# Quantised values as int32 in one ScalarE pass, another order of two ranges, and stores issued by ScalarE

### What is the reference?

```python
def act_qdq(x, bits=16):
    qmax = 2 ** bits - 1
    mn = jnp.minimum(jnp.min(x), 0.0)
    mx = jnp.maximum(jnp.max(x), 0.0)
    scale = jnp.maximum((mx - mn) / qmax, 1e-12)
    zp = jnp.clip(jnp.round(-mn / scale), 0, qmax)
    q = jnp.clip(jnp.round(x / scale) + zp, 0, qmax)
    return (q - zp) * scale
...
xq = act_qdq(x)                                  # range X; x is the convolution's output
up = act_qdq(einsum('bsh,ih->bsi', xq, wu))      # range U
gate = act_qdq(einsum('bsh,ih->bsi', xq, wg))    # range G
sig = fixed_qdq(sigmoid(gate), 1 / 65536)
gate = act_qdq(gate * sig)                       # range S
o = act_qdq(gate * up)                           # range O
return einsum('bsi,hi->bsh', o, wd)
```

### What was edited?

ScalarE scales a value and writes it rounded as int32, without adding the zero point; the scale is limited to keep both ends of the range inside. The subtraction passes go. x is laid out by the convolution's eviction in the order in which it is used. The quantisation of the sigmoid moves from ScalarE to VectorE in all tiles. The gated range (S) is begun ahead of up's (U), and the gate factor is formed ahead of up's factor in the first product. ScalarE issues the stores of the spilled products. The diagonal matmuls are made ready during up. The down projection starts on the high halves and waits for the low ones later.

```diff
-            def known_range(which, n, k=None, negated=()):
+            def range_begin(which, n):
 ...
+            def range_end(which, k=None, negated=()):
 ...
-                ch.then(V.tensor_scalar(par(which, ZP), r[:, 1:2], par(which, INV), MAGIC, ALU.mult, ALU.add))
-                ch.then(V.tensor_scalar(par(which, ZP), par(which, ZP), MAGIC, None, ALU.subtract))
+                ch.then(V.tensor_scalar(zero_point, r[:, 1:2], par(which, INV), None, ALU.mult))
+                ch(V.tensor_scalar(limit[:, 0:1], zero_point, -1.0, QMAX + 0.5, ALU.mult, ALU.add))
+                ch(V.tensor_scalar(limit[:, 1:2], zero_point, 0.5, None, ALU.add))
 ...
+                ch.then(V.scalar_tensor_tensor(limit, limit, BELOW, recip, ALU.mult, ALU.mult))
+                ch.then(V.tensor_scalar(par(which, INV), par(which, INV), limit[:, 0:1], limit[:, 1:2], ALU.min, ALU.min))
 ...
             def x_halves(c, s):
-                V.tensor_scalar(hi, by_row(xq[:, s]), par(X, ZP), VDN, ALU.subtract, ALU.mult).then_inc(xq_hi, 1)
+                V.tensor_scalar(hi, xi[:, s], VDN, None, ALU.mult).then_inc(xq_hi, 1)
-                V.tensor_scalar(xv[:, s], xq[:, s], par(X, ZP), VDN, ALU.subtract, ALU.mult).then_inc(xq_v, 1)
-                V.tensor_tensor(lo, by_row(xv[:, s]), hi, ALU.subtract).then_inc(xq_lo, 1)
+                V.scalar_tensor_tensor(lo, xi[:, s], VDN, hi, ALU.mult, ALU.subtract).then_inc(xq_lo, 1)
 ...
-            def gated(m, half, beside=None, quantise=False):
+            def gated(m, half, beside=None):
-                V.tensor_scalar(nv[:, half], gq, -1.0, par(G, ZP), ALU.mult, ALU.add).then_inc(s_nv, 1)
 ...
-                if quantise:
-                    dve.wait_ge(s_sig, n + 1)
-                    V.tensor_scalar(sq, sig, SIG_ONE, None, ALU.mult).then_inc(s_sq, 1)
+                dve.wait_ge(s_sig, n + 1)
+                V.tensor_scalar(sq, sig, SIG_ONE, None, ALU.mult).then_inc(s_sq, 1)
-                V.tensor_tensor_reduce(nv[:, half], nv[:, half], sq, 1.0, st2[:, 0:1], ALU.mult, ALU.max,
+                V.tensor_tensor_reduce(nv[:, half], ni[:, half], sq, 1.0, st2[:, 0:1], ALU.mult, ALU.max,
 ...
             def product(k, half, dst):
-                V.tensor_scalar(vg, qg[:, half], par(S, ZP), None, ALU.subtract).then_inc(s_vg2, 1)
-                V.tensor_tensor_reduce(dst, vg, vu[half], 1.0, st2[:, 1:2], ALU.mult, ALU.max,
+                V.tensor_tensor_reduce(dst, vg[:, half], vu[:, half], 1.0, st2[:, 1:2], ALU.mult, ALU.max,
 ...
-            d_integer(0, 0)
-            for t in range(KT):
-                ch.then(V.tensor_scalar(dgS[:, :], ident, dS[:, t:t + 1], None, ALU.mult))
-                dve.sem_inc(s_dg, 1)
-                dve.wait_ge(s_row, t + 1)
+            dve.wait_ge(s_row, KT)
             ch.then(V.tensor_scalar(rowv[:, :], bank[7][:, :], par(O, SC), 1.0 / (WUP * VDN), ALU.mult, ALU.mult))
+            d_low(0, 0)
 ...
             def factors(k, half, gate, up):
-                A.activation(qu[:, half], up, ACT.Identity, bias=par(U, ZP), scale=par(U, INV)).then_inc(s_q2u, 1)
-                A.activation(qg[:, half], gate, ACT.Identity, bias=par(S, ZP), scale=par(S, NINV)).then_inc(s_q2g, 1)
-                A.activation(vu[half], qu[:, half], ACT.Identity, bias=par(U, NZP)).then_inc(s_vu2, 1)
+                m = k - 3
+                if 0 <= m < SPILLED:
+                    act.dma_start(od_v[:, m, half * HALF:(half + 1) * HALF], prod[:, half]).then_inc(s_pos[half], 16)
+                up_factor(half, up)
+                gate_factor(half, gate)
 ...
             def down(c, s):
-                pe.wait_ge(s_dlo, c + 1)
+                pe.wait_ge(s_dhi, c + 1)
 ...
-                        for vh, wh in ((0, 0), (0, 1), (1, 0)):
+                        for wh in range(2):
+                            T.matmul(dst, hd[:, s, m * DC + t * P:m * DC + (t + 1) * P], wdT[:, m, wh],
+                                     start=(m == 0 and wh == 0), stop=False)
+                    pe.wait_ge(s_dlo, c + 1)
+                    for m in range(MT):
+                        first = CH + m * DC + t * P
+                        last = T.matmul(dst, hd[:, s, first:first + P], wdT[:, m, 0], start=False, stop=(m == MT - 1))
```

More of the change, by code:

```diff
@@ L47 @@
 NB = H // BLK
-MAGIC = 1.5 * 2.0 ** 23
+SMALL = 1e-30
+BELOW = 1.0 - 2.0 ** -21
 QMAX = 65535.0
@@ L307, in build @@
         nv = at(O_WG, [2, HALF], F32)
+        ni = at(O_WG, [2, HALF], I32)
         R_OFF = O_B
@@ L316, in build @@
         prod = kept[:, 0].rearrange("p (a b) -> p a b", a=2)
[L317 to L321, removed]
+        vg = at(O_A + 32 * KB, [2, HALF], I32)
+        vu = at(O_A + 48 * KB, [2, HALF], I32)
         o = O_A
@@ L347, in build @@
         rS = sb("rS", [P, 2, 1], F32)
-        dgS = sb("dgS", [P, P], F32)
-        st_hi = sb("st_hi", [P, 2 * MT], F32)
-        st_lo = sb("st_lo", [P, 2 * MT], F32)
+        st_hi = sb("st_hi", [P, 2 * MT + 1], F32)
+        st_lo = sb("st_lo", [P, 2 * MT + 1], F32)
         st = sb("st", [P, 5, 2], F32)
@@ L355, in build @@
         vmq = sb("vmq", [P, 2], U16)
+        vmi = sb("vmi", [P, 1], I32)
         st2 = sb("st2", [P, 2], F32)
@@ L358, in build @@
         bank = [ctx.enter_context(nc.psum_tensor(f"bank{i}", [P, 512], F32)) for i in range(8)]
-        X, G, U, S, O = range(5)
-        SC, INV, ZP, NSC, NINV, NZP = 0, 1, 2, 3, 4, 12
+        X, G, S, U, O = range(5)
+        SC, INV, ZP, NSC, NINV = range(5)
         def par(which, col):
@@ L653, in _ @@
             for half in range(2):
-                sp.wait_ge(s_q2g, 1 + half)
+                sp.wait_ge(s_q2u, 1 + half)
                 load_factor(ud_v, 1, half, uin, s_pin)
@@ L664, in _ @@
                     load_factors(tile_of(k), half, *place)
-                if k - 4 < SPILLED:
-                    for half in range(2):
-                        store_product(k - 4, half)
             sp.wait_ge(s_po, (SPILLED + 2) * 2 + 3)
@@ L946, in known_range @@
                 dve.sem_inc(s_st, 1)
+            def range_end(which, k=None, negated=()):
                 dve.wait_ge(s_red, which + 1)
-                r = rg[:, which, 5:7]
+                ends, r, limit, recip = red[:, which, :], rg[:, which, 5:7], rg[:, which, 12:14], rg[:, which, 14:16]
                 d, q, e, f, n_ = (rg[:, which, 7 + j:8 + j] for j in range(5))
-                ch.then(V.tensor_scalar(r, red[:, which, :], 0.0, 1.0 if k is None else k, ALU.max, ALU.mult))
+                zero_point = par(which, ZP).bitcast(I32)
+                ch(V.tensor_scalar(recip, ends, SMALL, None, ALU.max))
+                ch.then(V.tensor_scalar(r, ends, 0.0, 1.0 if k is None else k, ALU.max, ALU.mult))
+                ch(V.reciprocal(recip, recip))
                 ch.then(V.tensor_tensor(d, r[:, 0:1], r[:, 1:2], ALU.add))
@@ L964, in known_range @@
                     ch.then(V.tensor_scalar(par(which, dst), par(which, src), -1.0, None, ALU.mult))
-            known_range(X, STEPS + 1)
-            ch.then(V.tensor_scalar(gS[:, :], gS[:, :], par(X, SC), 1.0 / (WUP * VDN), ALU.mult, ALU.mult))
+            range_begin(X, STEPS + 1)
+            range_end(X)
             dve.sem_inc(s_par, 1)
+            V.tensor_scalar(gS[:, :], gS[:, :], par(X, SC), 1.0 / (WUP * VDN), ALU.mult, ALU.mult).then_inc(s_gsc, 1)
             def x_halves(c, s):
-                cols = slice(c * NC, (c + 1) * NC)
-                hi, lo = (xT[:, KT * h:KT * (h + 1), cols].rearrange("p r (q o) -> p q r o", o=CHAN) for h in range(2))
-                by_row = lambda v: v.rearrange("p (q r o) -> p q r o", r=KT, o=CHAN)
+                hi, lo = (xT[:, KT * h:KT * (h + 1), c * NC:(c + 1) * NC] for h in range(2))
@@ L1015, in _ @@
             dve.wait_ge(g_rd, MT)
-            known_range(G, 2 * MT, negated=((NSC, SC),))
+            range_begin(G, 2 * MT)
+            range_end(G, negated=((NSC, SC), (NINV, INV)))
             dve.sem_inc(s_par, 1)
-            dve.wait_ge(s_vma, 1)
-            V.tensor_scalar(vm[:, 0:1], vmq[:, 0:1], -1.0, par(G, ZP), ALU.mult, ALU.add).then_inc(s_vm, 1)
             dve.wait_ge(s_vma, 2)
             ch.then(V.tensor_scalar(vmq[:, 1:2], vm[:, 1:2], SIG_ONE, None, ALU.mult))
-            ch.then(V.tensor_tensor(vm[:, 2:3], vm[:, 0:1], vmq[:, 1:2], ALU.mult))
+            ch.then(V.tensor_tensor(vm[:, 2:3], vmi[:, :], vmq[:, 1:2], ALU.mult))
             ch.then(V.tensor_scalar(st[:, S, 0:1], vm[:, 2:3], -1.0, None, ALU.mult))
-            def gated(m, half, beside=None, quantise=False):
+            def gated(m, half, beside=None):
                 n = m * 2 + half
-                dve.wait_ge(s_gq, n + 1)
-                dve.wait_ge(s_pst[half], m * 16 + 16)
-                V.tensor_scalar(nv[:, half], gq, -1.0, par(G, ZP), ALU.mult, ALU.add).then_inc(s_nv, 1)
                 if beside is not None:
@@ L1048, in _ @@
                     units(MT - 1)
[L1049 to L1057, removed]
```

(104 more changed lines are left out.)

69 lines of the change are left out of this document (23 added, 46 removed).

### Where does the old version spend its time?

The page is one execution under the profiler, slowest core; times in us unless marked ns, Lnnn a source line. Parts: engine busy times, 40 slices in busy tenths (PEclk is TensorE's granted clock), DMA queues, the critical chain, the costliest instruction groups (busy, mean ns, idle before and its releaser), DMA issues.

```text
span 1125.6 us, 14382 instructions
## 1 busy us (share of the span) xinstructions
PE 886.9 (79%) x5467; PEld 487.0 (43%) x5467; DVE 823.3 (73%) x978; ACT 547.2 (49%) x474; POOL 67.5 (6%) x75
## 2 busy tenths in 40 slices
PE   7869998699999999987999998000000499999998
PEld 7668887544444444443444443000000244444443
DVE  3596999789787788598777789897799445555553
ACT  1103332362333333476877876598796423333330
POOL 2514421000000000000000000000000000000000
PEclk9969999899999999998999999555555699999999
DMA  9787688004332242457688685769983133333331
GB/s 341 270 244 233 183 248 235 1 2 176 132 140 102 102 168 93 168 186 278 260 326 320 263 325 220 273 241 424 424 358 117 61 112 116 117 118 116 118 118 47
DMA packets 64681, 218.79 MB, mean 194 GB/s; under 512 B 4800, under 2 KB 20544, under 8 KB 50560
## 3 DMA queue, kind: packets, MB, share of 16 engines
q1 hardware_dynamic: 64640, 218.26, 53.4%
HBM read 119.54 MB, written 98.70 MB: 194 GB/s over the span
## 4 chain that ended last, share of the span: by engine, by line
PE 67%; issue 16%; DVE 12%; ACT 3%; DMA 1%; SPq 0%; POOL 0%; DVEq 0%; ACTq 0%; POOLq 0%
PE bank L1603 31%; PE bank L1664 20%; PE bank L1529 5%; PE bank L1616 3%; PE bank L1450 2%; PE bank L1620 1%; PE bank L1500 1%; DVE sb_st_hi L994 1%; DVE sb_st_lo L995 1%; PE bank L1485 1%; DVE sb_arena L877 1%; DMA sb_arena<-in_x_turned 1%; ACT sb_arena L1291 1%; DVE sb_arena L1031 1%; DVE sb_st_hi L893 1%
## 5 line engine op out<-in xcount | busy, mean ns | idle before, releaser
L1603 PE MATMUL bank<-sb_arena 128*128 128x512 f16 x1920 | 420.0, 380 | 4.6 <-ACT sb_arena L1266 4.2
L1603 PEld LDWEIGHTS bank<-sb_arena 128*128 (+1 forms) x1920 | 187.2, 98 | 227.8 <-ACT sb_arena L1266 5.2
L1664 PE MATMUL bank<-sb_wd_region,sb_arena 128*128 128x512 f16 x1056 | 229.9, 381 | 0.0
L1664 PEld LDWEIGHTS bank<-sb_wd_region,sb_arena 128*128 128x128 f16 x1056 | 103.9, 98 | 125.7 <-issue 2.4
L1652 PE MATMUL bank<-sb_dgS,sb_ones 128*128 128x128 f32 x8 | 3.2, 498 | 186.3 <-DVEq L1125 186.3
L1249 ACT ACTIVATE sb_arena<-bank,sb_gS 128x512 f32<-128x512 f32 x88 | 60.5, 687 | 151.3 <-PE bank L1603 130.0
L994 DVE TENSOR_REDUCE sb_st_hi<-sb_arena 128x1 f32<-128x2048 f32 x44 | 100.2, 2278 | 2.2 <-ACT sb_arena L1249 2.2
L995 DVE TENSOR_REDUCE sb_st_lo<-sb_arena 128x1 f32<-128x2048 f32 x44 | 100.2, 2276 | 0.0
L1529 PE MATMUL bank<-sb_wd_region,sb_arena 128*128 128x128 f16 x1536 | 94.7, 223 | 0.0
L1529 PEld LDWEIGHTS bank<-sb_wd_region,sb_arena 128*128 128x128 f16 x1536 | 92.3, 100 | 4.2 <-issue 0.6
L1385 ACT ACTIVATE sb_arena<-sb_arena 128x2816 f16<-128x2816 f32 x16 | 40.8, 2550 | 87.9 <-DVE sb_arena L1103 87.9
(11 more groups left out here) (172 smaller groups left out, 1038.9 us busy)
## 6 DMA issues: line engine op xcount, KB each, us to landing
gate_raw<-sb_arena SPq DMA_DIRECT2D x11, 2048.0 KB, 6.3
sb_arena<-gate_raw SPq DMA_DIRECT2D x22, 1024.0 KB, 7.4
gated_raw<-sb_arena SPq DMA_DIRECT2D x20, 1024.0 KB, 4.1
sb_arena<-gated_raw SPq DMA_DIRECT2D x20, 1024.0 KB, 8.9
up_raw<-sb_arena SPq DMA_DIRECT2D x9, 2048.0 KB, 9.2
sb_arena<-up_raw SPq DMA_DIRECT2D x18, 1024.0 KB, 10.7
product_raw<-sb_arena SPq DMA_DIRECT2D x10, 1024.0 KB, 8.8
sb_arena<-product_raw SPq DMA_DIRECT2D x16, 640.0 KB, 6.1
```

The source lines that it names most:

```text
L1603: last = T.matmul(dst, lhs, rhs_of(xh * KT + k), start=(n == 0), stop=(n == 3 * KT - 1))
L1664: last = T.matmul(bank[s * DT + t][:, :], hd[:, s, o_:o_ + P], wdT[:, m, wh], start=(n == 0), stop=(n == 3 * MT - 1))
```

### What were the times without the change?

| what | value |
|---|---|
| median of 3 runs | 1128.05 us (1127.26 to 1130.71) |
| profiled execution: time, span | 1127.38 us, 1125.6 us |
| TensorE busy | 886.9 us (79%) |
| VectorE busy | 823.3 us (73%) |
| ScalarE busy | 547.2 us (49%) |
| mean DMA rate | 194 GB/s |
| longest wait of TensorE (before the diagonal matmuls) | 185.0 us |

### What was expected?

The prediction took TensorE's standstill between up and down as the place of gain, with DMA bounding the middle. It summed 5.8 + 1 + 10.9 + 4 + 9 - 1 - 1 = 28.7 us saved, thus 1099 us (1088 to 1110).

### Faster or slower?

The edit saved 3.1% of the run time.

The median of 4 runs after the change is 1093.35 us (1092.42 to 1094.56), beside 1127.99 us for the kernel before: a ratio of 0.9689 (95% interval 0.967 to 0.9708), 34.6 us less.

A forecast was written before the change was run, and what follows sets the result against it.

The forecast's parts named there:

- Where the time lies: The change acts mainly where TensorE stands still, from the end of up's projections to down's first matmul at 891.13 us.
- First halves: Product halves before the stores: dropping VectorE's 1.29 us subtraction saves 4 x 1.45 = 5.8 us.
- The middle, nine halves with stores: Products being stored: full DMA queues at 423 GB/s hold a half at 7.4 us, so about 1 us saved.
- The tail, eight halves: Product halves behind the stores: at VectorE's about 4.9 us a half, 8 x 1.35 = 10.9 us saved.
- First multiply: End of the up stage: its shorter end brings the first multiply of the products forward by some 4 us.
- Turn to down: From the end of the products to down's first matmul: about 10 us left of 19, counted as 9 saved.
- The cold clock: At the start of down, TensorE's colder clock gives back 1 us.
- x: Range of x: a few more small operations and the high half read from int32, 1 us slower.
- The rival, int32 read at half pace: Multiply at about 4.7 us in 44 halves, VectorE ending every stage, about 1140 us; slower overall was given 0.03.

### Why was the prediction right in its verdict and its time, and where a step failed?

The forecast was 1099 us (1088 to 1110); it came to 1093.35. The main cause of the gain is the stage of products, where TensorE stands still and which became 20.25 us shorter: one pass of VectorE over each of the 22 half tiles is gone. With a pass of 1.23 us put back there, and all else as changed, the kernel took 1106.82 us, 13.5 of the 34.6 us (by the traces 14.25 of the 20.25 us). The second part is the shorter turn from the products to the down projection, 9.15 us by the traces. Below, the first halves are 0 to 4 of the 22, the middle is 4 to 13, where products are stored, and the tail 13 to 21; SyncE is the engine that issues the loads.

Point by point:

- **Where the time lies: right.** The forecast looked mainly at the gap of TensorE, which went from 189 us between the end of up and down (185 of them in front of the diagonal matmuls) to 156. TensorE's own busy time hardly moved (886.9 to 884.3 us).
- **First halves: right.** 5.8 us were forecast from the lost pass (1.29 us and a gap), 5.45 came: 6.36 us a half to 5.00.
- **The middle, nine halves with stores: this step failed.** It said that two loads and one store of 1.05 MB make 7.4 us a half, "whoever issues them", and gave the change 1 us. The middle became 11.1 us shorter, 6.14 us a half. Bytes divided by rate is a bound for a whole stage, not for each half in it: loads may fall behind for a while without stopping anyone. What stopped VectorE was the store that had to empty one of two half buffers before the multiply could write to it again. With the stores issued by SyncE again, VectorE waited four times for a store, up to 4.9 us each, and the middle took 7.16 us a half; issued by ScalarE, 6.14. (Not parted from this: SyncE issues no load between the two stores of a pair, so its loads are also held back.) SyncE's stores lie in one queue with its loads (median 10.6 us to landing, and about 12 us for the one of each two that VectorE waited for); ScalarE's lie in a queue of their own (8.9 us), and the loads wait in their place (13.0 and 15.8 us in place of 10.9 and 13.0). By the Trainium skill, "DMA: Bandwidth & Descriptors", section "Queues, rings and completion order", SyncE and ScalarE have a queue row each, and a DMA engine takes turns between the rows that have work, packet by packet. The landing times agree with that: while the loads' went up to 24.5 us, the stores' stayed at 8.8 to 9.3 us from the third store on.
- **The tail, eight halves: mis-sized.** 10.9 us were forecast from VectorE's pace of 4.9 us, 3.7 came, at 5.80 us a half. VectorE's pace was right as the one it reaches when nothing holds it, but the forecast left out that loads fallen behind in the middle come due here: ScalarE waited 21.4 us in all for up's factors. With the loads halved, the tail ran at 4.94 us a half and the kernel took 1084.05 us; with the stores back on SyncE it ran at 4.94 as well, as the loads had not fallen as far behind (at most 14.9 us from issue to landing, where it was 24.5). What the middle gains by the stores (9.2 us) the tail gives back but for 2.2. The two errors of the forecast, 10.1 us too little in the middle and 7.2 us too much in the tail, nearly cancel; that the total came so close is in good part luck. (The 10.9 us are 8 times 1.36; with the 1.35 of the sum they are 10.8.)
- **What the stores' new issuer is worth: little.** Undone in the changed kernel it cost 2.0 us, with intervals that overlap, and 2.2 us between the first and the last multiply by the traces; done alone in the kernel before it brought 3.4 us (1124.46 us). The same page of the Trainium skill, under "Issuing engines are not separate DMA queues", says that starting DMAs on several engines saves only the time of issuing, since all run on the same 16 DMA engines. For the rate this trace agrees (427 against 423 GB/s); the order in which waiting transfers land changed all the same, and that is what moved time from the middle into the tail.
- **First multiply: right in the sum, mis-sized in its parts.** With 1 us forecast lost at x and 4 gained at the end of up, 3 were forecast and 3.9 came (725.38 to 721.47 us). But 1.25 us of scatter ahead of x worked against the change here. From the first matmul of gate to the first multiply it is 5.97 us less, not 4, and the kernels of the experiments, alike up to there, show 5.85 to 6.32. Three parts make it up. TensorE ends up's matmuls 2.7 us sooner after gate's first, where it had waited twice for ScalarE to empty a bank (3.0 and 1.3 us before, not at all after), against 1.15 us more in one wait for the weights. VectorE ends the last gated half 5.7 us behind up's last matmul in place of 8.6. And from there to the first multiply it is 14.7 us against 15.1: the new order of the ranges gained at most 0.4 us in this place, as VectorE still reduces the last half of up (4.6 us) between the two ranges, and ScalarE forms both gate factors (3.9 us) before the first of up. That ScalarE's and VectorE's shorter work frees these 5.6 us is read from the traces, and neither this nor the order was tried alone.
- **Turn to down: right.** "About 10 us are left of 19": 9.73 are left of 18.88. The cold clock was forecast at 1 us back; the first 22 matmuls took 7.16 us, with a granted clock of 0.71 on average from 857 to 866 us (between the levels of 1.2 and 2.4 GHz, after 156 us of standing still), later 22 took 4.91. The kernel before also started down at the low level (0.50 from 891 to 894 us), and down as a whole became 0.5 us longer. With TensorE waiting for the low halves again, the turn was 12.96 us and the kernel took 1097.18 us.
- **x: right.** 1 us was forecast, 0.8 came: from the convolution's last eviction to the first gate matmul it is 9.46 us in place of 8.65, by the longer range and the high halves (0.75 us from uint16, 1.23 us from int32). The first gate matmul itself came 2.06 us later, but the other 1.25 us are there before x is touched, and within what this moment scatters from run to run (210.94 to 214.85 us). By the Trainium skill, "VectorE: DVE Perf Modes", section "What auto-detection actually checks", the fastest mode of a one-source operation wants 16-bit types on both sides; these two times agree.
- **The rival, int32 read at half pace: did not happen.** The multiply takes 2.35 us from int32 as from float32.

The pieces measured by undoing them (13.5 for the pass, 3.8 for the low halves, 2.0 for the stores) make 19.3 of the 34.6 us. Of these the pass is shown clear of the scatter; the other two lie within overlapping intervals and are borne out by their traces. The rest was not undone on the chip: the diagonal matmuls and the subtraction ahead of down (6.4 us by the trace before) and the earlier first multiply (3.9 us) are read from the traces. The parts do not simply add: the pass is worth more where SyncE issues the stores, 18.0 us between first and last multiply (141.95 against 123.93), than where ScalarE does, 14.25 us, though the kernel before has a third ScalarE pass besides.

### What carries over to other kernels?

Where full queues and a waiting engine meet, ask which transfer the engine waits for, and not only how many bytes there are: a store that frees a buffer should not lie behind loads that nobody needs yet, and the median landing time can hide it (8.8 and 9.0 us in the kernel before, while the slower store of each pair took up to 10.8 us from SyncE). Then add up the bytes to the end of the stage, for what falls behind comes due in it later, and an improvement in one stretch is checked against the stretch behind it. A pass over the data is worth its full time only where its engine sets the pace with TensorE idle; of VectorE's 62.7 us and ScalarE's 79.3 us that this change took away, the time shows 34.6 us, and of these the products and the turn to down hold 29.4 us of the span's 32.9.

### What did the runs show of the hardware?

- The same ten stores took 10.6 us (median; 9.0 to 12.1) to land from SyncE's queue among its loads, and 8.9 us from ScalarE's own, at the same rate of all queues (417 and 418 GB/s). The price was paid by the loads: up's took 19.6 us in place of 13.1 (medians, 735 to 830 us).
- ScalarE writes 2048 columns as int32 without a bias in 2.00 us, and as uint16 with a bias in 2.09 us. The wider type did not show as a cost; the two differences were not parted.
- Loads of 0.52 MB in place of 1.05 MB kept the queues 96% busy at 361 GB/s, where whole ones reach 418 GB/s at 101% (745 to 795 and 745 to 800 us). So a load of half the bytes kept the queues busy for more than half as long.
